# Closing norms of batch half 0 placed between the expert units of half 1

**Profiler page.** How to read it: one execution, slowest core, us unless ns; L and a number is a source line. 1 busy time by engine, 2 the same in 40 slices (tenths; PEclk the granted TensorE clock), 3 DMA queues, 4 the chain that set the end, 5 groups by cost and what they waited for, 6 DMA issues and landing times.

```text
span 616.7 us, 7388 instructions
## 1 busy us (share of the span) xinstructions
PE 501.3 (81%) x2236; PEld 384.7 (62%) x2236; DVE 413.6 (67%) x501; ACT 346.2 (56%) x751; POOL 298.7 (48%) x217
## 2 busy tenths in 40 slices
PE   0999988394698999999997989898874569999920
PEld 0888876141476767767785949898554546656620
DVE  6566777905978998998993531141366758768756
ACT  4367764246799899899711120010333349989821
POOL 7469899800977897879892000001011005545500
PEclk9999999657699999999999555555555569999975
DMA  7922000007222423343233423000000000000001
GB/s 127 287 39 35 2 1 0 0 2 278 87 86 97 161 93 148 102 151 107 85 121 68 103 85 86 1 1 0 1 0 0 2 0 1 2 1 0 0 1 34
DMA packets 27859, 36.87 MB, mean 60 GB/s; under 512 B 7154, under 2 KB 24754, under 8 KB 25138
## 3 DMA queue, kind: packets, MB, share of 16 engines
q1 hardware_dynamic: 27106, 36.06, 19.5%
q10 hardware_dynamic: 720, 0.40, 0.5%
HBM read 33.70 MB, written 2.75 MB: 59 GB/s over the span
## 4 chain that ended last, share of the span: by engine, by line
PE 34%; issue 21%; POOL 17%; ACT 14%; DVE 12%; DMA 1%; ACTq 0%; POOLq 0%; DVEq 0%
PE ps L970 9%; ACT wsel L611 7%; POOL hx L464 7%; PE ps L857 6%; PE ps L768 4%; ACT arena L602 4%; POOL arena L375 3%; PE ps L947 2%; POOL scanbufs L442 2%; PE ps L874 2%; PE ps L779 2%; DVE wsel L1270 2%; POOL wsel L442 1%; PE ps L957 1%; POOL arena L384 1%
## 5 line engine op out<-in xcount | busy, mean ns | idle before, releaser
L602 ACT ACTIVATE arena<-arena,Aneg 128x252 f32<-128x252 f32 x256 | 102.8, 495 | 7.5 <-DVE arena L1225 4.0
L442 POOL TENSOR_TENSOR scanbufs<-scanbufs,arena 128x1024 f32<-128x1024 f32 x32 | 75.7, 2365 | 52.5 <-DVE scanbufs L1270 52.5
L464 POOL TENSOR_TENSOR hx<-arena,hx 128x512 fp32r<-128x512 f32 x32 | 41.3, 1291 | 80.5 <-ACT hx L741 80.5
L442 POOL TENSOR_TENSOR wsel<-wsel,arena 128x1024 f32<-128x1024 f32 x32 | 75.5, 2360 | 4.2 <-DVE wsel L1270 4.2
L1270 DVE TENSOR_TENSOR_SCAN wsel<-arena,ps 128x1024 f32<-128x1024 f32 x32 | 72.5, 2266 | 5.5 <-PE ps L857 3.0
L1270 DVE TENSOR_TENSOR_SCAN scanbufs<-arena,ps 128x1024 f32<-128x1024 f32 x32 | 72.7, 2272 | 4.8 <-issue 2.3
L768 PE MATMUL ps<-blockdiag,features 128*128 128x256 f32 x256 | 62.3, 389 | 15.0 <-DVE blockdiag L1163 15.0
L768 PEld LDWEIGHTS ps<-blockdiag,features 128*128 128x128 f32 x256 | 50.1, 196 | 22.2 <-issue 15.0
L857 PE MATMUL ps<-scanbufs,ident 128*128 128x256 f32 x256 | 59.7, 386 | 0.5 <-POOL scanbufs L442 0.5
L857 PE MATMUL ps<-wsel,ident 128*128 128x256 f32 x256 | 58.9, 383 | 0.0
L1419 DVE TENSOR_TENSOR arena<-arena,ps 128x512 f32<-128x512 f32 x64 | 44.0, 687 | 19.6 <-ACT arena L730 13.7
(11 more groups left out here) (203 smaller groups left out, 839.5 us busy)
## 6 DMA issues: line engine op xcount, KB each, us to landing
arena<-C_rows SPq DMA_DIRECT2D x16, 1024.0 KB, 4.8
wsel<-joint SPq DMA_DIRECT2D x64, 128.0 KB, 2.8
features<-in_xr SPq DMA_DIRECT2D x8, 256.0 KB, 5.2
arena<-in_WrT SPq DMA_DIRECT2D x1, 2048.0 KB, 8.5
joint<-arena SPq DMA_DIRECT2D x1, 2048.0 KB, 7.3
w<-in_w SPq DMA_DIRECT2D x3, 512.0 KB, 5.3
arena<-in_x SPq DMA_DIRECT2D x1, 1024.0 KB, 8.6
out_h<-h SPq DMA_DIRECT2D x2, 256.0 KB, 2.6
```

What stands on the lines that cost most here:

```text
L442: pool.tensor_tensor(x, x, c, ALU.mult).then_inc(sem(f"hC_ready{d}"), 1)
L464: pool.tensor_tensor(hx[:, n % 4, 1], hg[:, n % 4], hx[:, n % 4, 0].bitcast(F32), ALU.subtract)\
L602: ins = act.activation(decay[d][o % 2][:, :, n, lo:lo + L - 1], src[:, :, lo:lo + L - 1], ACT.Exp, scale=Aneg[:, d, e * STATES + n:e * STA ...
```

**Timings so far.**

| | before |
|---|---|
| median of three runs | 620.25 us (618.81 to 621.81) |
| profiled execution | 618.55 us, span 616.7 us |
| granted TensorE clock, mean over the span | 0.806 of full speed |
| PE busy over the span | 501.3 us, 81% |
| VectorE busy | 413.6 us, 67% |
| ScalarE busy | 346.2 us, 56% |
| GpSimd busy | 298.7 us, 48% |
| start of the first expert unit; of the first fold | 504.60 us; 586.86 us |

**Reference program.**

```python
def _L1_ffn_ref(x, gate_w, gate_b, w1, b1, w2, b2, gamma, beta):
    gate_logits = x @ gate_w + gate_b
    topk_vals, topk_idx = jax.lax.top_k(gate_logits, K)
    topk_w = jax.nn.softmax(topk_vals, axis=-1)
    h = jax.nn.relu(jnp.einsum('bsh,ehf->bsef', x, w1) + b1)
    expert_out = jnp.einsum('bsef,efh->bseh', h, w2) + b2
    sel = jnp.take_along_axis(expert_out, topk_idx[:, :, :, None], axis=2)
    moe = jnp.sum(topk_w[..., None] * sel, axis=2)
    y = x + moe
    mu = jnp.mean(y, axis=-1, keepdims=True)
    var = jnp.var(y, axis=-1, keepdims=True)
    return (y - mu) / jnp.sqrt(var + EPS) * gamma + beta
...
h = _layernorm(h + _L1_ffn_ref(h, ...), axis=-1)
```

**Modification.** The loops of ScalarE, TensorE and VectorE over the two passes are written out (GpSimd keeps its loop). The fold of half 0 goes into the second pass after the second product of unit 2, into bank 7, which that pass does not write before unit 16; half 1 is folded after the loop. The closing norms become 14 parts of one to two VectorE instructions. For half 0 the parts stand in the second pass behind the gating of units 3 to 5, 8, 11 to 17, 20, 23 and 24; ScalarE's squares stand in units 7 and 19 and its roots in units 10 and 22. For half 1 all 14 parts follow the loop in the old order. The arithmetic is the same.

```diff
@@ -469,9 +469,15 @@
         def _(act):
             def layernorm_part(n, ts, huge=False):
 
+                layernorm_squares(n, ts, huge)
+                layernorm_root(n, ts)
+
+            def layernorm_squares(n, ts, huge=False):
                 act.wait_ge(sem("centered"), n)
                 act.activation(squares[:, ts], squares[:, ts] if huge else centered[:, ts], ACT.Square, scale=LN_ROW)\
                    .then_inc(sem("squared"), 1)
+
+            def layernorm_root(n, ts):
                 act.wait_ge(sem("varsum"), n)
                 act.activation(stats[:, 3, ts], stats[:, 2, ts], ACT.Sqrt, bias=cvec[:, 2:3],
                                scale=1.0 / D).then_inc(sem("rooted"), 1)
@@ -716,7 +722,7 @@
                 act.activation(gates3T[:, hf * HALF:(hf + 1) * HALF], banks(2 * hf, 2 * hf + 2, 96), ACT.Copy)\
                    .then_inc(sem("gatesT_ready"), 1)
             act.wait_ge(sem("moe_loaded"), MOE_LOADS * 16)
-            with act.Fori(0, CHUNKS // 2) as c2:
+            for c2 in range(CHUNKS // 2):
                 def take_y(r):
                     act.wait_ge(sem("second_done"), c2 * (2 * E) + ((r + 1) * E + 4))
                     act.activation(yT[:, bass.ds(c2 * (2 * BANK) + r * BANK, BANK)], ps[:, 6 + r, :], ACT.Copy)\
@@ -741,9 +747,13 @@
                     act.activation(hx[:, n % 4, 0], hg[:, n % 4, :], ACT.Copy).then_inc(sem("hx_high"), 1)
                     if n == E + 3:
                         take_y(0)
+                    if c2 and n in (7, 19):
+                        layernorm_squares(7 if n == 7 else 8, HALF_TILES[0])
+                    if c2 and n in (10, 22):
+                        layernorm_root(7 if n == 10 else 8, HALF_TILES[0])
                 take_y(1)
-            for n in range(4):
-                layernorm_part(7 + n, HALF_TILES[n // 2])
+            for n in range(9, 11):
+                layernorm_part(n, HALF_TILES[1])
 
 
         @block.tensor
@@ -1033,7 +1043,7 @@
             pe.wait_ge(sem("w2_low"), 1)
             pe.wait_ge(sem("gatesT_ready"), 2)
             pe.wait_ge(sem("gate_planes_ready"), 2)
-            with pe.Fori(0, CHUNKS // 2) as c2:
+            for c2 in range(CHUNKS // 2):
                 def first(n):
                     e = n % E
                     at = c2 * (2 * BANK) + (n // E) * BANK
@@ -1058,6 +1068,8 @@
                     if e == 0:
 
                         pe.wait_ge(sem("y_taken"), c2 * 2 + (n // E + 1))
+                        if c2 and n == E:
+                            pe.wait_ge(sem("fold_taken"), 1)
                         pe.nop(nofuse=True)
                         pe.matmul(ps[:, 6 + n // E, :], b2[:], gates3T[:, bass.ds(at, BANK)], start=True, stop=False)
 
@@ -1067,6 +1079,14 @@
                         mm = pe.matmul(ps[:, 6 + n // E, :], w2s[:, e, :], hx[:, e % 4, part, :], start=False,
                                        stop=(e == E - 1 and part == 1))
                     mm.then_inc(sem("second_done"), 1)
+
+                def fold_half(hf):
+
+                    pe.wait_ge(sem("y_taken"), 2 * hf + 2 + 2)
+                    for i, t_ in tiles_of(hf):
+                        mm = pe.matmul(half_rows(1 if hf else 7)[:, i, :], yT[:, t_ * P:(t_ + 1) * P], fold[:],
+                                       start=True, stop=True)
+                    mm.then_inc(sem("rows_done"), 1)
 
                 first(0)
                 for n in range(3):
@@ -1078,13 +1098,9 @@
                     if n + 4 < 2 * E:
                         first(n + 4)
                     second(n)
-            for hf in range(2):
-
-                pe.wait_ge(sem("y_taken"), 2 * hf + 2 + 2)
-                for i, t_ in tiles_of(hf):
-
-                    mm = pe.matmul(half_rows(hf)[:, i, :], yT[:, t_ * P:(t_ + 1) * P], fold[:], start=True, stop=True)
-                mm.then_inc(sem("rows_done"), 1)
+                    if c2 and n == 2:
+                        fold_half(0)
+            fold_half(1)
 
 
         @block.vector
@@ -1408,7 +1424,41 @@
                 hs_ = slice(hf * HALF, (hf + 1) * HALF)
                 dve.wait_ge(sem("gatesT_ready"), hf + 1)
                 dve.tensor_copy(gate_planes[:, hs_], gates3T[:, hs_]).then_inc(sem("gate_planes_ready"), 1)
-            with dve.Fori(0, CHUNKS // 2) as c2:
+            def closing(hf, part):
+
+                ts = HALF_TILES[hf]
+                over = lambda x: x.unsqueeze(1).broadcast_to([P, TILES // 2, D])
+                over_rows = lambda x: x.unsqueeze(2).broadcast_to([P, TILES // 2, D])
+                cen, sq = centered[:, ts], squares[:, ts]
+                st = [stats[:, k, ts] for k in range(4)]
+                n = 7 + 2 * hf + (part >= 9)
+                if part == 0:
+                    dve.wait_ge(sem("rows_done"), 7 + hf)
+                    event(dve.tensor_tensor(cen, half_rows(1 if hf else 7), h[:, ts], ALU.add), "fold_taken", hf + 1)
+                if part in (1, 9):
+                    link(dve.tensor_reduce(st[0], cen, AX_X, ALU.add))
+                if part in (2, 10):
+                    link(dve.tensor_scalar(st[1], st[0], 1.0 / D, None, ALU.mult))
+                    event(dve.tensor_tensor(cen, cen, over_rows(st[1]), ALU.subtract), "centered", n)
+                if part in (3, 11):
+                    dve.wait_ge(sem("squared"), n)
+                    event(dve.tensor_reduce(st[2], sq, AX_X, ALU.add), "varsum", n)
+                if part in (4, 12):
+                    dve.wait_ge(sem("rooted"), n)
+                    link(dve.reciprocal(st[0], st[3]))
+                    link(dve.tensor_scalar(st[1], st[0], LN_ROW, None, ALU.mult))
+                if part == 5:
+                    link(dve.tensor_tensor(sq, cen, over_rows(st[1]), ALU.mult))
+                if part == 6:
+                    link(dve.tensor_tensor(sq, sq, over(gamma_all[:]), ALU.mult))
+                if part == 7:
+                    link(dve.tensor_tensor(sq, sq, over(beta_all[:]), ALU.add))
+                if part == 8:
+                    link(dve.tensor_tensor(cen, sq, h[:, ts], ALU.add))
+                if part == 13:
+                    event(dve.tensor_tensor(h[:, ts], cen, over_rows(st[1]), ALU.mult), "final_ready", hf + 1)
+
+            for c2 in range(CHUNKS // 2):
                 def gate_rows(n):
                     e = n % E
 
@@ -1423,20 +1473,22 @@
                 for n in range(2 * E):
                     if n + 1 < 2 * E:
                         gate_rows(n + 1)
+                    if c2 and 3 <= n < 6:
+                        closing(0, n - 3)
+                    if c2 and n == 8:
+                        closing(0, 3)
+                    if c2 and 11 <= n < 18:
+                        closing(0, n - 7)
+                    if c2 and n == 20:
+                        closing(0, 11)
+                    if c2 and 23 <= n < 25:
+                        closing(0, n - 11)
                     if n % 2 == 0:
                         dve.wait_ge(sem("hx_high"), c2 * (2 * E) + (n + 1))
                         dve.tensor_tensor(hx[:, n % 4, 1], hg[:, n % 4], hx[:, n % 4, 0].bitcast(F32), ALU.subtract)\
                            .then_inc(sem("low_even"), 1)
-            for hf in range(2):
-                ts = HALF_TILES[hf]
-                over = lambda x: x.unsqueeze(1).broadcast_to([P, TILES // 2, D])
-                dve.wait_ge(sem("rows_done"), 7 + hf)
-                link(dve.tensor_tensor(centered[:, ts], half_rows(hf), h[:, ts], ALU.add))
-                layernorm(7 + 2 * hf, squares[:, ts], "ln4_ready", hf + 1, ts)
-                link(dve.tensor_tensor(squares[:, ts], squares[:, ts], over(gamma_all[:]), ALU.mult))
-                link(dve.tensor_tensor(squares[:, ts], squares[:, ts], over(beta_all[:]), ALU.add))
-                link(dve.tensor_tensor(centered[:, ts], squares[:, ts], h[:, ts], ALU.add))
-                layernorm(8 + 2 * hf, h[:, ts], "final_ready", hf + 1, ts)
+            for part in range(14):
+                closing(1, part)
 
 
 def kernel(**inputs):
```

**Effect.** The edit hardly moved the run time (+0.39%).

The changed kernel takes 622.66 us (median of 8 runs, 621.73 to 623.10) against 620.30 us before: ratio 1.0039, 95% interval 1.0026 to 1.0053. It is slower by 0.4%.

A forecast was written before the change was run, and what follows sets the result against it. TensorE was taken to bound the second pass's units. 12.7 us leave the tail, 0.8 go back (11.9 gross); the pass grows 6.6 us (fold 1.8, VectorE 3.5, ScalarE 1.3): 5.3 us less, 615.0 us, 8 in 10 between 610.5 and 619.0.

The forecast's parts named there:

- The norms of half 0 leave the tail: End of the kernel: VectorE's closing norms of half 0, 12.7 us with nothing overlapping, are taken out of the tail.
- Half 1's fold waits for the last copy, 0.8 us: After the loop: half 1's fold must wait for the last copy, so 0.8 us of the gain go back.
- The fold inside the pass costs its 1.8 us: Second pass: TensorE bounds the units, so half 0's fold moved there costs its 1.8 us.
- VectorE stalls the pass by 3.5 us: Second pass: some 9 us of norms, partly bunched, against 0.23 us free per unit stall the pass by 3.5 us.
- the buffers between the engines should hide about 1 us of each bunch: Second pass: seven units in a row need 5 us against 1.6 us free; buffers hide about 1 us per bunch.
- ScalarE's visits cost 1.3 us, half hidden: Second pass: two squares, two roots and a table load, 3 us in all, half hidden behind other stalls: 1.3 us.
- Loops written out: nothing: Loops over the two passes: writing them out was counted as costing nothing.
- The way to the other side, four table loads and full stalls, 626 us: Second pass: four 1.28 us table loads, inserted instructions stalling TensorE fully (9 + 7 + 1.8 us): 626 us; no own chance.

**Why the prediction was wrong.**

It forecast 615.0 us, 5.3 us less, and 610.5 to 619.0 as the range; 622.66 us was measured, 2.4 us more than before. The main cause is VectorE's place between the units: the norm parts and their visits to ScalarE, put between the units, lengthened the second pass by 11.2 us, since with all but the first part and all visits moved behind the loop, and the fold left in the pass, it took 43.55 us instead of 54.79. That is nearly all of the 12.7 us that the tail lost. Some 3.5 us of the 11.2 are VectorE and GpSimd holding each other up: with GpSimd idle in the pass, the same parts and visits cost 7.8 us.

- *The norms of half 0 leave the tail.* Right: the closing norms after the loop went from 24.96 to 12.22 us.
- *Half 1's fold waits for the last copy, 0.8 us.* The wait came, but from the last copy to the first norm instruction it took 4.36 us instead of 1.64, 2.7 us more. The fold's 16 matmuls took 3.67 us at half the clock; at full clock, with the norms after the loop, the same fold took 2.00 us. So about 1.7 of the 1.9 us that the term lacked are the clock.
- *The fold inside the pass costs its 1.8 us.* Right in size: the pass with the fold and the one part that frees its bank grew by 2.2 us, of which the fold's matmuls take 1.9.
- *VectorE stalls the pass by 3.5 us.* This is the step that failed. With ScalarE's visits left out, VectorE's instructions alone lengthened the pass by 51.74 - 43.55 = 8.2 us. The 9 us of work were taken from the tail, where GpSimd is idle; in the pass the same instructions took 13.0 us (the sum of their groups), because six of them met GpSimd's subtractions. With those subtractions left out of the pass they took 9.3 us again, and the cost of parts and visits fell from 11.2 to 7.8 us: that is 3.5 of the 4.7 us by which the term was too small. The other part of the term, "the buffers between the engines should hide about 1 us of each bunch", came out near. By it a bunch of seven parts loses 5 - 1.6 - 1 = 2.4 us, so about 2.1 us for six of them; six of them cost 1.80 us with GpSimd idle and 3.54 us with GpSimd working, and 0.37 us when they were spread over every second unit with GpSimd idle. The 1.2 us that remain of the 4.7 stay open, since no run has GpSimd idle and ScalarE's visits left out.
- *ScalarE's visits cost 1.3 us, half hidden.* Without them the pass was 3.05 us shorter, as much as the five instructions take themselves (3.10 us): nothing was hidden. The squares and the table load hold up ReLU and copy, and VectorE, which is late already, waits for them: its wait for the ReLU was 7.7 us with the visits and 5.0 us without.
- *Loops written out: nothing.* Right: the first pass took 42.73 us before and 42.62 after.
- *The way to the other side, four table loads and full stalls, 626 us.* The first half did not come true: one table load (1.28 us) stands in the pass, and ReLU and copy go on after the root without another. The second half came near in size (VectorE 8.2 us of 9, ScalarE 3.05 of 3.1, the fold 2.2 of 1.8), but for VectorE not by its reason: without blocking, spread parts cost a small part of their length.

The sum as measured in the profiles: 12.7 us gained, 13.4 lost in the pass (2.2 fold and its part, 8.2 VectorE, 3.05 ScalarE), 2.7 lost at the last fold: 3.4 us slower, where the medians say 2.4; the difference is within what single executions scatter. Against the forecast the pass lost 6.8 us more (VectorE 4.7, ScalarE 1.75, the fold 0.4), and the wait for the last fold 1.9 us more. With the fold of half 0 left in the pass and its norms behind the loop, where they start ahead of the last fold, the kernel took 618.49 us, 0.9979 of before.

The Trainium skill states the blocking on its page "SBUF — State Buffer", section "Who interferes with whom": a VectorE instruction with two SBUF inputs contends with a GpSimd instruction that reads SBUF, `tensor_scalar` can do so through a two-port mode, `tensor_reduce` on this chip never does; the shared pair of ports is an exclusive lock, and the order of issue decides who blocks. The traces agree: adds and products with both inputs in SBUF went from 0.69 to 1.18 or 1.46 us beside GpSimd, the small `tensor_scalar` from 0.17 to as much as 1.05, the reduction kept its 0.68 us, and GpSimd went from 1.29 to 1.72 us where VectorE was first. Read before the prediction, it would have shown that a duration taken from the tail does not hold between the units.

**What to carry to other kernels.**

An engine that is 80% busy in a pipelined loop has no free fifth to give to work that comes in bunches. Put in front of the instruction that the other engines wait for, the norm parts and their visits cost 7.8 us bunched and 4.0 us in small pieces with room to catch up between them, both with GpSimd idle. A duration holds only beside the same neighbours, so before VectorE's work is moved next to a busy GpSimd, count its instructions with two SBUF inputs and its small `tensor_scalar` ones. To separate two such costs, cross them (bunched or spread, GpSimd working or idle): spreading alone left the pass as long as it was (54.79 to 54.74 us), because the parts then met GpSimd more often, and with GpSimd idle it brought 3.8 us.

**What the hardware showed that was not expected.**

In proportion the blocking falls hardest on the smallest instructions: a `tensor_scalar` on 128 x 8 numbers, 0.17 us of work, took 0.65 to 1.05 us in the pass.

The last fold ran at either of TensorE's two levels, with the same wait of 0.69 us before it. In the changed kernel the granted clock was 1.00 up to 600 us and 0.50 (1.2 GHz) from 601 us, after a stretch (590 to 600 us) in which TensorE was busy 8.35 of 10 us, and the fold took 3.67 us, as it did with one norm part in every second unit. It took 2.00 us with the norms after the loop (TensorE busy 8.99 of 10 us from 580 to 590 us), 2.00 us with the parts bunched and GpSimd idle, and 2.04 us with ScalarE's visits left out, where the gaps of the pass were nearly the same as in the changed kernel (7.13 of 8.90 us from 590.00 to 598.90 us). With one part in every second unit and GpSimd idle it took 3.46 us. So the gaps of the pass alone don't decide it, and what does stays open; it is worth about 1.7 us here.

Executions of one and the same kernel differ in the clock as well. With the parts bunched and GpSimd idle, four of ten took 615.6 to 616.1 us at a mean granted clock of 0.811 to 0.813, and six took 618.5 to 618.7 us at 0.805 to 0.806; the trace with its fold of 2.00 us is one of the four. That the last fold makes this difference is not shown, for none of the six has a trace.
